# Two stages' masks of the transposed scores: zeros put into the exponentials by GpSimd instead of mask products on TensorE, with new orders of work

**Trace summary.** One profiled execution on the slowest core, in us unless ns is written; L12 is line 12 of the kernel. 1 busy time (PEld: TensorE's weight loads), 2 busy tenths in 40 slices (PEclk: granted clock), 3 DMA queues, 4 the chain that ended last, 5 costly groups with the idle time before them and its releaser, 6 DMA issues.

```text
span 1224.7 us, 35043 instructions
## 1 busy us (share of the span) xinstructions
PE 1182.9 (97%) x14292; PEld 956.4 (78%) x14292; DVE 783.5 (64%) x2123; ACT 484.0 (40%) x1126; POOL 207.1 (17%) x319
## 2 busy tenths in 40 slices
PE   5999999999999999999999999999999999999987
PEld 4877888877778888787788687888778778877866
DVE  4556577786986556555876856665785676467641
ACT  1343333322344363353344254434334435343533
POOL 0022122211111012111211121022022012112110
PEclk9999999998999999999999999999999999999998
DMA  7700001011202000001110100100011001001000
GB/s 248 295 2 2 2 3 44 2 44 44 88 2 71 6 14 6 6 9 49 45 56 6 44 13 16 35 18 13 6 44 56 6 17 45 1 7 44 11 6 10
DMA packets 22940, 43.98 MB, mean 36 GB/s; under 512 B 6528, under 2 KB 16896, under 8 KB 19712
## 3 DMA queue, kind: packets, MB, share of 16 engines
q1 hardware_dynamic: 21824, 40.30, 9.2%
q10 hardware_dynamic: 960, 1.44, 0.3%
HBM read 39.63 MB, written 2.10 MB: 34 GB/s over the span
## 4 chain that ended last, share of the span: by engine, by line
PE 76%; DVE 11%; issue 9%; POOL 2%; SPq 1%; DMA 0%; ACT 0%; POOLq 0%; DVEq 0%; ACTq 0%
PE bank L662 21%; PE bank L655 19%; PE bank L752 6%; PE bank L648 6%; PE bank L704 6%; PE bank L729 6%; DVE neg_max L1002 4%; PE bank L724 3%; PE bank L696 3%; PE bank L740 2%; DVE weight L1112 2%; PE bank L718 2%; DVE weight L1106 1%; PE bank L765 1%; POOL root L606 1%
## 5 line engine op out<-in xcount | busy, mean ns | idle before, releaser
L1002 DVE TENSOR_REDUCE neg_max<-bank 128x4 f32<-128x512 f32 x320 | 201.6, 682 | 51.4 <-PE bank L704 51.3
L606 POOL TENSOR_TENSOR root<-var_eps,halves 128x1 f32<-128x1 f32 x128 | 73.7, 577 | 832.4 <-DVE var_eps L1054 832.2
L875 ACT ACTIVATE exps_t<-bank 128x512 f32<-128x512 f32 x320 | 169.6, 609 | 90.9 <-PE bank L740 90.5
L662 PE MATMUL bank<-x_t,weights_A 128*128 128x128 f32 x1024 | 136.7, 282 | 2.8 <-ACT x_t L857 2.6
L662 PEld LDWEIGHTS bank<-x_t,weights_A 128*128 128x128 f32 x1024 | 125.7, 195 | 11.7 <-ACT x_t L857 4.9
L662 PE MATMUL bank<-x_t,weights_F 128*128 128x128 f32 x1024 | 125.8, 280 | 1.0 <-ACT x_t L857 0.9
L662 PEld LDWEIGHTS bank<-x_t,weights_F 128*128 128x128 f32 x1024 | 121.2, 195 | 4.6 <-ACT x_t L857 1.7
L655 PE MATMUL bank<-weights_F,exps_t 128*128 128x256 f32 x512 | 120.5, 382 | 0.0
L704 PE MATMUL bank<-k_eo,q_t 32*128 32x256 f32 x1536 | 111.0, 399 | 0.0
L752 PE MATMUL bank<-exps_t,v_one 128*32 128x128 f32 x3072 | 105.7, 276 | 2.1 <-ACT exps_t L875 0.8
L857 ACT COPY x_t<-bank 128x256 f32<-128x256 f32 x128 | 46.7, 381 | 153.2 <-PE bank L648 153.1
(11 more groups left out here) (104 smaller groups left out, 1734.0 us busy)
## 6 DMA issues: line engine op xcount, KB each, us to landing
weight<-in_fside SPq DMA_DIRECT2D x16, 1024.0 KB, 4.9
weights_A<-in_weights_A SPq DMA_DIRECT2D x4, 1028.0 KB, 18.2
weights_F<-in_weights_F SPq DMA_DIRECT2D x2, 2054.0 KB, 16.9
drop_raw<-in_drop SPq DMA_DIRECT2D x16, 256.0 KB, 5.3
x_hat<-in_x SPq DMA_DIRECT2D x16, 128.0 KB, 2.1
out<-x_sum SPq DMA_DIRECT2D x16, 128.0 KB, 1.7
ctx_t<-in_ctx_t SPq DMA_DIRECT2D x13, 128.0 KB, 4.9
rows_A<-in_rows_A SPq DMA_DIRECT2D x3, 512.0 KB, 19.0
```

Source lines behind the costliest of these rows:

```text
L606: nc.gpsimd.tensor_tensor(root[x][:], var_eps[x][:], halves[:, e:e + 1], ALU.pow).then_inc(done["root"], 1)
L662: mm = nc.tensor.matmul(dst[:, 128 * f:128 * f + 128], w[:, c, 128 * f:128 * f + 128], tokens_t[:, c, :], start=(c == 0), stop=(c == KC - 1))
L875: nc.scalar.activation(dst, score_bank(x, "ST", s, j)[:], ACT.Exp, scale=DH ** -0.5).then_inc(done["exp"], 1)
L1002: nc.vector.tensor_reduce(neg_max[x][:, j, :], heads, AX_X, ALU.max, negate=True).then_inc(done["max"], 1)
```

**Old kernel.**

| | before |
|---|---|
| median of three runs | 1228.22 us |
| the profiled execution | 1226.54 us |
| its span, first to last instruction | 1224.7 us |
| TensorE busy | 1182.9 us (97%) |
| VectorE busy | 783.5 us (64%) |
| ScalarE busy | 484.0 us (40%) |
| GpSimd busy | 207.1 us (17%) |
| mean granted TensorE clock | 0.992 |

**Reference program.**

```python
# A0: self attention, causal mask and a key padding mask    A1: context, key padding mask
# A2: context, a 128x128 mask per sample                     A3: context, scores times a given weight, mask per head
# A4: context, no mask                                       A5: self attention, one 128x128 mask for all samples
scores = einsum('bhqd,bhkd->bhqk', q, k) / sqrt(16)
scores = where(mask, scores, -inf)            # A2: -1e10; A5: where(mask, -inf, scores)
out    = einsum('bhqk,bhkd->bhqd', softmax(scores), v) @ Wo
```

**Change tried.** In A0 and A5 "ST" writes no mask any more; A2 keeps it. "S" keeps all of its masks, so the maximum is still over masked scores. In A0 and A5 GpSimd works over each group of exponentials in place after "exp", a new beat "cap", and "PV" waits for "cap" instead of "exp". In A0 it is an `affine_select` that keeps an entry where the query is not before the key and writes zero elsewhere; the padding part of A0's mask becomes a bias of the activation, as in A1. In A5 it is an int32 product of the exponentials' bits with a table `sxs_limit` of ones and zeros, repeated for the four heads. The table is made once by VectorE from `sxs_t`, a transposed copy of the shared mask that is loaded by one more DMA. Four "cap" beats for a sample stand in the GpSimd lane ahead of "root" of A0 and of A5, 128 in all. The strings of all five engines and of the three kinds of places are new; the number of beats on TensorE, VectorE, ScalarE and SyncE stays, on GpSimd it goes from 243 to 371.

```diff
+PRELOADED = {"S": ("A0", "A1", "A2", "A5"), "ST": ("A2",)}
+CAPPED = [s for s in ("A0", "A2", "A5") if s not in PRELOADED["ST"]]
 def pool_lane(x):
     for s in STAGES:
+        if s in CAPPED:
+            yield from (("cap", s, j) for j in range(GROUPS))
...
                 sp.dma_start(sxs_raw[:], dram["sxs"]).then_inc(sxs_loaded, 16)
+                sp.dma_start(sxs_t_raw[:], dram["sxs_t"]).then_inc(sxs_loaded, 16)
...
+                def cap_exponentials(x, s, j):
+                    pool.wait_ge(done["exp"], nth(x, "exp", s, j))
+                    e = exps_t[EXP_AT[x, s]][:, slots(j), :]
+                    if s == "A0":
+                        nc.gpsimd.affine_select(out=e, in_=e, compare_op=ALU.is_ge, fill=0.0, base=0,
+                                                pattern=[[0, GH], [1, N]], channel_multiplier=-1).then_inc(done["cap"], 1)
+                    else:
+                        pool.wait_ge(sxs_made, 2)
+                        nc.gpsimd.tensor_tensor(e.bitcast(I32), e.bitcast(I32), four(sxs_limit[:]), ALU.mult
+                                                ).then_inc(done["cap"], 1)
...
                 def transposed_scores(x, s):
-                    masked = ATTN[s]["mask"] in (0, 2, 3)
+                    masked = s in PRELOADED["ST"]
...
                 def outputs(x, s, j):
-                    pe.wait_ge(done["exp"], nth(x, "exp", s, j))
+                    made = "cap" if s in CAPPED else "exp"
+                    pe.wait_ge(done[made], nth(x, made, s, j))
...
-                        if s == "A1":
+                        if s == "A1" or (s == "A0" and s in CAPPED):
                             nc.scalar.activation(dst, score_bank(x, "ST", s, j)[:], ACT.Exp, bias=col_bias[x][:, 0:1], scale=DH ** -0.5
...
-                    dve.wait_ge(sxs_loaded, 16)
+                    dve.wait_ge(sxs_loaded, 32)
+                    nc.vector.tensor_scalar(sxs_limit[:], sxs_t_raw[:], 0.0, 1.0, ALU.is_equal, ALU.mult).then_inc(sxs_made, 1)
```

More of the change, by code:

```diff
@@ L54 @@
 STAGES = ["A0", "A1", "F0", "A2", "A3", "A4", "A5", "F1"]
+PRELOADED = {"S": ("A0", "A1", "A2", "A5"), "ST": ("A2",)}
+CAPPED = [s for s in ("A0", "A2", "A5") if s not in PRELOADED["ST"]]
+ADDED = [s for s in ("A0", "A2", "A5") if s not in PRELOADED["S"]]
 LN = {
@@ L186 @@
 TENSOR = """
[L187 to L200, removed]
+13425112200200101013111034300300111100000110400410010322505141202215222220002001500110111113332011033330331523444043
@@ new lines @@
+21003030201310103330333334444203344003403411220000001220210012220202555112112555111150212222155430024250413245444324
+44444224534315424222235341235210000050235533312555533330345524250350031141534550425511111110434153154402444442245042
+00222200300514015505455501022455353312052315100411131333233512501301324444444422120441532222430021423002010103555525
+55313550533311054323253203240011114006122665132451364461366663666644424222663461651164352646217576742445772474555527
+77227767776765727866665887683387688868788838338877687787773767767678686875767886886888888786668766666868876878676853
@@ new lines @@
+84546476767787777444437735848878888668766668876668787634586863354339677996479978777797999754999969794958796548988985
+8885988554a999aa9a9999a99aaaa9785aaa6aaa96a7a79666699a9a9a6758775a97767aaa9aaa7aa9a76a857a87999a9aaaa999989a96a69a96
+875a7a9aa96aaaaaa67a59a65665ba7bba796666b88b9b699bbb999b98b8b88bba9967b96b9b78788b77b7ba7aaaababbb9babababb968a9b8ab
+8ba6996b96bb9999bb989a8bab9b6caccb98bcbcbbbbbccccbccbccaccabc9cb9a7aac8cb78aacb79ca98888a78ccc7ccccbc9ca87c87c97d9ad
+dcbaddcccddddbdddd9999ddbbdcd89bbbbbacbdcdcdb8b8ddc98dd9b8eddddeeddededcecceeedccecceceeeecdededdecbebedcdaeab9dc9ee
@@ L205 @@
[L205 to L214, removed]
+10354211220220022211110100030134333330014000001014441000040154521111515555020130110030222433113130020033333000003022
@@ new lines @@
+22334203344341110021000011101212512220010000000000202152424444422522524544443413152315555352323133030531121121031121
+51151412315405045003343004424424225212251015222321251241014000104555525333404313433533031303223411151050223252500424
+54434342415444404003410222012321034344315555355251545535253335341121121514045450023205553532222232544444406166511316
+66663663343336365565552644666646177722442777774444447765287778868888876877777866768877877786688688585568666688688787
+67667888767677678536666676868688686656776463833776788678876787777787676776765576545539549496999979888878897888886869
@@ new lines @@
+6866779979789999979884aaa9aaaaa99a5a9979aa7777a7a99aaaa9a86855858a98a9a79969a9a68a67797aaa89898a868aaaa9a9697a9aa667
+666699a9a99a995b9999b9b9a777777bbbbb69baa99aba6a9abab8abaa8a8aba96bbbb9b98a96bab9a9b9899b9ba8abaaab9bb8888ba8989bbbb
+9b6caccaaaacccccbcbbc9ccbbc9b7cccbcc7c7a79999989cbbcbbcbabbab8bbcbcbacb7ddd8addddd8ddbccd9dcbdabcdcccddddcdcbbbbbd99
+8e9eeddeeeededdcececeeeddbedbbbeeeedebcbcaacaaaddddadeceedeeecdcdcc9fcccffcccccffffcffeeefdddffefceeeecefceffffefedf
+ccdcdcffdecedfdfecdfbcccedcdcdddddffafbbbfbbffffcfdededeeefeeefeececefedcbdbbdbdefbfeefabadcfaeeffefefdfefcfffffeffa
@@ L215 @@
+eeeefeddfddfdbfefcccccbcfefebfebdffffffbceddedccceededeeeffffddddddffecfffffefededddeffffdf
 """
 SCALAR = """
[L217 to L224, removed]
+13425010111110000031001010322140222222000015011111333320331534444402003110133333340403400020122022205551521111152225
@@ new lines @@
+43025000013444443242242524423415023555533335325031415111550143154444242222040002001555504553321333501111132513444444
+21222203240000203555525135330311153143000162513224224461446666664626116453276455557275277772776676686573383388888688
+78777737667687767888888866666688876854647444777774388888768666676834863396747777979999954997498655559888885a999999aa
+aaaa978aa6a6669699a75777a796aaaa7aa85799a999aa9a69875a9aaaaaa5666ba6696888b8b9999bbbb98bb679b77787ba7aaaabbbbba968ba
+b696b9999bb99abcb98bbbbcbccccccacbcaaaacb78888ac8a7cccc7c987cd9a9cb99dccdddddd9dbbbdb8bcdb88dc9ddddbeddeecccceeeedce
@@ L230 @@
+26666664422777777333888836688767655878788664444337788666449999795595577aaaa99aa9985588a66a77aa99a6666abbbbb777b79689
+896baababb99cccccbcb888877aca9c99988ddddcdcdbbb99deeeedeeddcceeffffeedfdfcacaaaecfeffbfbccddffadaeeebbbbffebfebccccd
+dccfeeeefddddeeffffddff
 """
 SYNC = """
-0010122123334455450123456666077718882999378aaa94abbb5ccc6bddd7cdeee8fff9eafbcdef
+0113001452224433550123456666077718882799938aaa94bbb5abccc6ddd7ceee8fff9defabcedf
 """
 EXP_PLACES = """
-21222211222112122211211222111112112000100001200212112222212211112201010012012210110110111011110000111010101100101111
@@ L237 @@
-111102221122
+21111112201112112002102022000200002022012220002222000020000020122222002022201112210222002201220022200201000000000010
+111011000111
 """
 OUT_PLACES = """
-100001100101001000001110100101010001001111110101101001101110100011011100011100111000001000001111
+101100011110000100001001000000010010001110111111101110111101011111000011110111011100000011111111
 """
 PLACES = """
-76574475012357415216074123560472137421302356743232347610546217603542716343140276350271436720752071412713560413253535
@@ L245 @@
[L245 to L259, removed]
+76547745475012370645170234147650137243625014736516516536302476516135163510423251307276541230647516307542316747052374
@@ new lines @@
+06204242063621574261572725225703647504512367054270136502106473561267670413676576051524671314502674135046430721530303
+50312064753030123064715640234706074715237407703737061520625437152643052634173410657231051707213217237324650231464623
+15047625424571302741516145632027104526374501425316704532356123576152067324521540162754702163505472135434573560435727
+15260714756152340517625374121506215307652107346750121523461572634517304261307207564170702513764546720137645764745270
+61345272610523746502501502513075157032504673062540613161673162457036161245630357124650656343634270156342707461357402
@@ new lines @@
+61472613504612154154515474632074723215607243710607065243637464643744105247367031405272317640254317640343762012563417
+02567102612060347506213602424745272314562713701374650127634576034537064153732150646437462505461702454617026475316727
+62045362071465327404741065424546473106452745301726451360507416052075303604751303131264713023245160241572536107274523
+01061607416327502341570436236126351704261374245026470571342561506106175301110306475021067253410753151520647103602031
+35467231347370256734373240530762431705371056245745361254612460735462646407126347547512063470150510263570314265031503
@@ new lines @@
+51374023635716345762525103456710345434023404032035671420356401752364046125250547635051247530651370650650565056762431
+05762423057264214263053712640230571432343762057311374306217435062541365326326327041232756037252354167350241757456302
+45631740523615236552251726535353172453051630744242514207563140752670526021037561021402147324264234326051762063501426
+51137402651326740532163720451607073202730471256314247527570631513247035135361520707641243067254125436012457362154730
+262621054626046064640464464
@@ L359, in program @@
```

(11 more changed lines are left out.)

11 lines of the change are left out of this document (6 added, 5 removed).

**Predicted.** TensorE's own work was taken to set the time. From the profiled 1226.5 us, 27.8 of mask steps came off and 5.1 of PV waits were added, other terms 0: 1203.8, so 1204 us, range 1195 to 1215.

**Outcome.** Faster: a run takes 3.1% less time than it did.

The changed kernel took 1189.0 us (median of four runs, 1185.2 to 1195.8), against 1228.2 before: a ratio of 0.969 (95% interval 0.964 to 0.974). In two later groups of runs the ratio was 0.969 (0.968 to 0.971) and 0.966 (0.964 to 0.969). The forecast was 1204 with a range of 1195 to 1215: the direction was right, the size was not. The profiled execution took 1185.2 us. Three executions of the later groups took 1293, 3988 and 3987 us (one each of e16, the kernel before and e15); they ran in a slower state and are in no number here.

What follows compares the result with a forecast made beforehand.

Steps and rivals of the forecast that it cites:

- The mask products, 27.8 us by 32 steps of 0.87: TensorE: 128 mask matmuls go from A0 and A5, in 32 beats of four, saving 0.87 us each, 27.8 in all.
- The busy time, 34.9: TensorE: upper bound of the mask matmuls' saving, by busy time instead of distances between starts, 34.9 us.
- The product at 1.3 us: GpSimd, A5's caps: each of 64 int32 products takes 1.3 us, low end 0.73, high end 2.9.
- The select at 0.87: GpSimd, A0's caps: each of 64 affine_select takes 0.87 us, low end 0.61, high end 1.17.
- 5.1 us come back as waits: TensorE's PV waiting for caps: missing time 33.2 us, times 0.41 is 13.6, less 8.5 before, costs 5.1 us.
- 3 us of VectorE, not on the path: 0: VectorE's line 1112 meeting A5's caps: 4 to 5 of 64 delayed some 0.7 us, 3 us, counted as 0.
- The new order may be better or worse elsewhere by some us: 0, plus or minus 4: New order strings: effect outside the other terms counted as 0, plus or minus 4 us.
- the 42 us without matmuls: TensorE: some 42 us without a matmul in the kernel before; 42 to 50 us idle afterwards named as a right sign.
- Rival A: Caps hidden altogether, low costs, and the order gains up to 4 us elsewhere: 1193 to 1197 us; chance 0.13.
- B: Caps cost their upper ends or GpSimd's roots are late: 1211 to 1223 us; chance 0.13.
- C: Slow int32 product, A5's PV waits for four caps in turn: slower than before, 1233 us (unscaled 1294); chance 0.05.
- D: TensorE wasn't the bound, VectorE takes over with neg_max and line 1112: 1224 to 1229 us; chance 0.03.

Runs made afterwards that it cites:

- e16: Changed kernel with A5's GpSimd product cut in two halves of 128x256, a repeat run: 1184.2 us, ratio 0.966 to the kernel before.
- e15: Kernel before's orders, mask matmuls gone from A0 and A5, caps on a scratch tile, PV waiting for exp: 1237.4 us, ratio 1.007.
- e1: Changed kernel's new orders, but all masks back on TensorE and no caps: 1204.9 us, ratio 0.983 to the kernel before.
- e4: Changed kernel's new orders, no masks in "ST" of A0 and A5, no caps: 1178.2 us, ratio 0.961 to the kernel before.
- e12: Changed kernel unchanged, measured again in a later group of runs: 1186.2 us, ratio 0.966 to the kernel before.
- e3: Changed kernel with caps, but the old orders and places of the kernel before: 1274.6 us, ratio 1.039 to the kernel before.

**Why the prediction was wrong.**

- The mask products, 27.8 us by 32 steps of 0.87: right, 26.7 measured (e1 to e4). The busy time, 34.9, would have been too much.
- The product at 1.3 us: right. The select at 0.87: too dear, 0.637, near the low end of 0.61; the line-rate of the Trainium skill (GPSIMD Engine Reference, Engine selection), which had pointed to the low end, was the better guide.
- "5.1 us come back as waits" for "PV": wrong in place. PV's waits fell from 8.5 to 7.0 us, and the caps' part of them is 1.3. The caps do cost, 11.0 us (interval of the ratios about 2 us either way, 7 us by e12), but some 8 of them through VectorE.
- "3 us of VectorE, not on the path: 0" is the step that failed there. I counted meetings with line 1112, because the trace before showed them on it, and left out the short instructions behind each maximum, on which TensorE waits at once. For line 1112 itself the 3 us were right (48.5 us busy against 45.6 in e4), but it is on the path: it stands ahead of three of the nine losses. VectorE's added busy time was 14.6 us (782.5 in e4, 797.1 after). The reading of the earlier trace rows was off as well: line 1112 ends 0.54 us after the GpSimd product ends (183.62 against 183.08), not 0.68; no term hung on it.
- "The new order may be better or worse elsewhere by some us: 0, plus or minus 4" is the step that put the time outside the range: it was 21.5 us better (e1). I had treated the 42 us without matmuls as what stays, and they fell to 28.6 in e1; the excess of steps over their undisturbed length (150 us over the whole trace, 285 by the lower quartiles) was never summed. Why the new order is better in the middle stays open.
- Together: 1226.4 - 21.5 - 26.7 + 11.0 = 1189.2. With my term of 0 for the orders it would have been 1210.7, inside the range; the two errors, 21.5 and 6, partly offset each other.
- Rival A's time was near, 1193 to 1197, but for another reason: the caps were not hidden, and the order gained 21.5 us instead of 4. Rivals B, C and D didn't come, though C's place, A5's PV behind four caps, is what e3 shows in the old orders, with products of only 1.3 us.

**What to carry to other kernels.**

A change that comes with a new written-out order is two changes: price the order by itself, by what all steps have in excess of their undisturbed length, and not only by the bound engine's idle time. A long GpSimd instruction can cost through every VectorE instruction that it holds up ahead of a hand-over to TensorE, the shortest as well as the long ones. And the same caps can cost 7 to 11 us in an order made for them and 75 us in one that is not (e3 against before less the masks), half of it as waits for the caps.

**What the runs showed of the hardware that I had not expected.**

- A VectorE instruction over 16 elements (0.165 us) took up to 1.25 us beside GpSimd's product of 1.3, with one SBUF input as well as with two.
- GpSimd's int32 product with two inputs runs at the pace of the float32 one: 1.298 us for 512 elements, 0.754 for 256. The select takes 0.637 for 512, 0.292 for 128: 0.90 ns for each element more.
- e3, with 128 matmuls fewer than before, was 48 us slower. TensorE had 82.5 us without a matmul against 41.8, and its mean granted clock was 0.973 against 0.992: where it stands idle more, its clock is lower too.
